# Thirty normalised layers over 16 streams: inverse roots of four streams at once on VectorE, GpSimd centres and scales

## The diff under test

The power on GpSimd goes. VectorE computes the inverse roots of four streams (32 values in each partition) together, in nine small instructions over three steps that stand between its statistics: variance plus epsilon, a first guess from the bits of the number, and Newton steps. VectorE no longer scales tiles. GpSimd subtracts the mean from four of a stream's eight tiles, waits for the roots of the stream's group of four, and scales all eight tiles in one instruction.

The copy behind the flip adds 1.0. For the four centred tiles the weights hold the bias divided by 128 on top: as the rows of a centred tile sum to zero and the columns of the weights do too, the added 1.0 brings in the bias alone. So one of the two bias products goes. For the other four tiles the added 1.0 meets the centred weights and adds nothing. The silu takes two streams with one instruction, in every other step. The statistics of a stream come one step later. Outside the iterations, the sums of the expert weights (the folds) change places in a later stage.

```diff
@@ -30,6 +30,7 @@
     H = E_W1.shape[2]
     HC = H // P
     TOKENS = B * N
+    BATCH, ROOT_OPS = 4, 9
 
     COUPLES = [(low, high) for low in range(NE) for high in range(low + 1, NE)]
     PAIRS = len(COUPLES)
@@ -99,7 +100,8 @@
 
         resid_all = sb("resid", [P, STREAMS, TILES, D])
         resid = [resid_all[:, s] for s in range(STREAMS)]
-        state = [sb(f"state{s}", [P, TILES, ROW]) for s in range(STREAMS)]
+        state_all = sb("state", [P, STREAMS, TILES, ROW])
+        state = [state_all[:, s] for s in range(STREAMS)]
         values = [t[:, :, 0:D] for t in state]
         turned_all = sb("turned", [P, 4, TILES, D])
         turned = [turned_all[:, j] for j in range(4)]
@@ -114,8 +116,10 @@
         x1_var = [sb(f"x1_var{j}", [P, TILES]) for j in range(4)]
         x1_rstd = [sb(f"x1_rstd{j}", [P, TILES]) for j in range(4)]
         shift = [sb(f"shift{j}", [P, 2, TILES]) for j in range(4)]
-        it_vars = [sb(f"it_vars{j}", [P, TILES]) for j in range(4)]
-        it_rstd = [sb(f"it_rstd{j}", [P, TILES]) for j in range(8)]
+        row_stats = sb("row_stats", [P, STREAMS, TILES // 2, 6])
+        it_rstd = sb("it_rstd", [P, STREAMS, TILES])
+        root_work = sb("root_work", [P, 4, BATCH * TILES])
+        root_var, root_square, root_term, root_guess = [root_work[:, j] for j in range(4)]
         row_vars = [sb(f"row_vars{j}", [P, TILES]) for j in range(4)]
         row_rstds = sb("row_rstds", [P, 4, 4, TILES])
 
@@ -177,9 +181,10 @@
 
         w_gnn0 = sb("w_gnn0", [P, GW])
         w_ffn = sb("w_ffn", [P, P])
+        w_ffn_and_bias = sb("w_ffn_and_bias", [P, P])
         w_mix = sb("w_mix", [P, 2, P])
         h_bias = sb("h_bias", [P, 3, GW], BF16)
-        bias_mv = [sb(f"bias_mv{j}", [P, 4, P], BF16) for j in range(2)]
+        bias_mv = [sb(f"bias_mv{j}", [P, P], BF16) for j in range(2)]
 
         def part(t, first, n):
             return t.rearrange("p t d -> p (t d)")[:, first:first + n]
...
@@ -376,8 +380,8 @@
 
         X_LAG, H_LAG, NUM_LAG, X1_LAG, H0_LAG = 1, 2, 3, 4, 5
         GNN0_SLOTS = STREAMS + H0_LAG + 1
-        SILU_LAG, STATS_LAG, SCALE_LAG, FLIP_LAG, EVAC_LAG = 1, 2, 5, STREAMS - 3, STREAMS - 2
-        POOL_TILES = 6
+        STATS_LAG, ROOT_LAG, FLIP_LAG, EVAC_LAG = 3, 7, STREAMS - 3, STREAMS - 2
+        CENTRED = TILES // 2
 
         PEEL_FROM, PEEL_EACH = STREAMS + 2, 3
         PEELED = PEEL_EACH * (GNN0_SLOTS - PEEL_FROM)
...
@@ -569,12 +573,15 @@
 
             def iteration(base):
                 for s in range(STREAMS):
-                    pool.wait_ge(it_var, base + (s + 1))
-                    nc.gpsimd.tensor_tensor(it_rstd[s % 8][:, :], it_vars[s % 4][:, :], minus_half[:, 0:TILES],
-                                            ALU.pow).then_inc(it_pow, 1)
-                    pool.wait_ge(it_pow, base + (s + 1))
-                    nc.gpsimd.tensor_tensor(values[s][:, 0:POOL_TILES, :], values[s][:, 0:POOL_TILES, :],
-                                            wide(it_rstd[s % 8][:, 0:POOL_TILES]), ALU.mult).then_inc(it_scaled, 1)
+                    pool.wait_ge(it_stats, base + (s + 1))
+                    rows = values[s][:, 0:CENTRED, :].rearrange("p (i h) d -> p i h d", h=2)
+                    nc.gpsimd.tensor_tensor(rows, rows, of_stats(row_stats[:, s], 1)[:, 0:CENTRED // 2, :].unsqueeze(3)
+                                            .to_broadcast([P, CENTRED // 2, 2, D]), ALU.subtract
+                                            ).then_inc(it_centred, 1)
+                    pool.wait_ge(it_root, base + (BATCH * (s // BATCH) + BATCH))
+                    pool.wait_ge(it_centred, base + (s + 1))
+                    nc.gpsimd.tensor_tensor(values[s], values[s],
+                                            wide(it_rstd[:, s, :]), ALU.mult).then_inc(it_scaled, 1)
 
             iteration(0)
             with pool.Fori(STREAMS, STEPS, STREAMS) as q:
@@ -725,6 +732,7 @@
             nc.vector.tensor_tensor(wr_c[:, :], wr[:, :], ring[2][:, 4, 0:NE], ALU.subtract)
             link(nc.vector.tensor_copy(crow[:, :, 0:D], bias_rows[:, :, 0:D]))
             link(nc.vector.tensor_tensor(crow[:, 1, 0:D], ring[3][:, 0, :], bias_rows[:, 1, 0:D], ALU.add))
+            link(nc.vector.scalar_tensor_tensor(w_ffn_and_bias[:, :], crow[:, 1, 0:D], 1.0 / D, w_ffn[:, :], ALU.mult, ALU.add))
             for piece in range(3):
                 link(nc.vector.tensor_copy(cpart[:, piece, :, :], crow))
                 if piece < 2:
@@ -734,8 +742,7 @@
                 nc.vector.tensor_copy(h_bias[row, :, :],
                                       cpart[row, piece, 0, :].unsqueeze(1).to_broadcast([1, 3, GW]))
                 for j in range(2):
-                    last = nc.vector.tensor_copy(bias_mv[j][row, :, :],
-                                                 cpart[row, piece, 1 + j, 0:D].unsqueeze(1).to_broadcast([1, 4, P]))
+                    last = nc.vector.tensor_copy(bias_mv[j][row, :], cpart[row, piece, 1 + j, 0:D])
             link(last)
             dve.wait_ge(prep_t, 3)
             nc.vector.tensor_copy(params[:, :, 0], ring[1][:, 4, 0:NE])
@@ -744,21 +751,54 @@
             link(nc.vector.tensor_scalar(fold[:, :], fold[:, :], 1.0 / D, None, ALU.mult))
             prep_ready[0] = chain[0]
 
+            def root(base, c, j):
+                before = 2 * base + (ROOT_OPS - 1) * c
+                v, square, term, guess = root_var, root_square, root_term, root_guess
+                if j == 0:
+                    dve.wait_ge(it_stats, base + (BATCH * c + BATCH))
+                    batch = slice(BATCH * (c % (STREAMS // BATCH)), BATCH * (c % (STREAMS // BATCH)) + BATCH)
+                    nc.vector.tensor_scalar(v.rearrange("p (s h) -> p s h", h=2),
+                                            row_stats[:, batch].rearrange("p s i (h e) -> p (s i) h e", h=2)[:, :, :, 2],
+                                            1.0 / D, EPS, ALU.mult, ALU.add).then_inc(it_newton, 1)
+                    return
+                dve.wait_ge(it_newton, before + j)
+                if j == 1:
+                    nc.vector.tensor_scalar(guess.bitcast(I32), v.bitcast(I32), -0.5, float(0x5f3759df), ALU.mult,
+                                            ALU.add).then_inc(it_newton, 1)
+                elif j == 2:
+                    nc.vector.tensor_tensor(square, guess, guess, ALU.mult).then_inc(it_newton, 1)
+                elif j == 3:
+                    nc.vector.tensor_tensor(term, square, v, ALU.mult).then_inc(it_newton, 1)
+                elif j == 4:
+                    nc.vector.scalar_tensor_tensor(square, term, -10.0 / 3.0, term, ALU.add, ALU.mult
+                                                   ).then_inc(it_newton, 1)
+                elif j == 5:
+                    nc.vector.scalar_tensor_tensor(guess, square, 5.0, guess, ALU.add, ALU.mult).then_inc(it_newton, 1)
+                elif j == 6:
+                    nc.vector.scalar_tensor_tensor(square, guess, -0.5 * 0.375 ** 3, guess, ALU.mult, ALU.mult
+                                                   ).then_inc(it_newton, 1)
+                elif j == 7:
+                    nc.vector.tensor_tensor(term, square, v, ALU.mult).then_inc(it_newton, 1)
+                else:
+                    at = BATCH * (c % (STREAMS // BATCH))
+                    nc.vector.scalar_tensor_tensor(it_rstd[:, at:at + BATCH, :].rearrange("p s t -> p (s t)"), term,
+                                                   1.5 * 0.375, guess, ALU.add, ALU.mult).then_inc(it_root, BATCH)
+
             def iteration(base, peeled=False, tail=False, slots=range(STREAMS)):
                 for k in slots:
-                    (n, s), (m, r) = stages([STATS_LAG, SCALE_LAG], k, base, peeled, tail)
+                    (n, s), = stages([STATS_LAG], k, base, peeled, tail)
+                    c, phase = (k - ROOT_LAG) // BATCH, (k - ROOT_LAG) % BATCH
+                    rooting = phase < ROOT_OPS // 3 and not (tail and c >= 0 or peeled and c < 0)
                     if n is not None:
                         dve.wait_ge(silu_done, n + 1)
-                        statistics(pair_stats[s % 4], values[s]).then_inc(it_stats, 1)
-                    if m is not None:
-                        dve.wait_ge(it_pow, m + 1)
-                        for t in range(POOL_TILES, TILES):
-                            last = nc.vector.tensor_scalar(values[r][:, t, :], values[r][:, t, :],
-                                                           it_rstd[r % 8][:, t:t + 1], None, ALU.mult)
-                        last.then_inc(it_scaled_v, 1)
-                    if n is not None:
-                        dve.wait_ge(it_stats, n + 1)
-                        variance(it_vars[s % 4][:, :], pair_stats[s % 4]).then_inc(it_var, 1)
+                    for i in range(TILES // 2):
+                        if n is not None:
+                            last = nc.vector.bn_stats(row_stats[:, s, i, :],
```

(63 more changed lines are left out.)

## The computation

```python
def _ln(x): return (x - x.mean(-1)) / sqrt(x.var(-1) + eps)

def _L0_ffn_ref(x, ln_w, ln_b, W, b):
    N_ITERS = 30
    def step(h, _):
        h = h + 0.01 * jnp.tanh(h)
        h = h * jax.nn.sigmoid(h)
        h = _layernorm(h, ln_w, ln_b)
        h = jnp.einsum('bsc,dc->bsd', h, W) + b
        return (h, None)
    x, _ = jax.lax.scan(step, x, None, length=N_ITERS)
    return x

# x, adj: (128, 128, 128) float32
x = x + _L0_gnn_ref(_layernorm(x), adj, ...)     # attention over each 128 x 128 graph
x = x + _L0_ffn_ref(_layernorm(x), ...)          # 30 iterations of the step above
x = x + _L1_gnn_ref(_layernorm(x), adj, ...)     # relu(x W0 + (adj x) W1 + bias)
x = x + _L1_ffn_ref(_layernorm(x), ...)          # 2 of 8 experts for each row, gelu
return x
```

## The kernel as it stood

| what | value |
|---|---|
| time, median of 3 executions | 2496.25 us (2487.27 to 2496.48) |
| span of the profiled execution | 2490.5 us |
| busy share of the span: TensorE (PE), VectorE (DVE), ScalarE (ACT), GpSimd (POOL) | 95%, 83%, 76%, 81% |
| the same between 700 and 1200 us, within the iterations | 99%, 100%, 96%, 98% |
| granted TensorE clock between 700 and 1200 us | 1.00 of full speed |
| ScalarE per stream: tanh (L1160), silu (L1163), copy (L1151), mean of one | 1037, 1068, 1012 ns |
| chain of waits that ended last, over the span | DVE 57%, PE 32%, issue 6% |

### Its profile

How to read it: one execution, slowest core, us unless ns; L and a number is a source line. 1 busy time by engine, 2 the same in 40 slices (tenths; PEclk the granted TensorE clock), 3 DMA queues, 4 the chain that set the end, 5 groups by cost and what they waited for, 6 DMA issues and landing times.

```text
span 2490.5 us, 61267 instructions
## 1 busy us (share of the span) xinstructions
PE 2377.8 (95%) x19696; PEld 2312.4 (93%) x19953; DVE 2070.8 (83%) x5803; ACT 1882.4 (76%) x2317; POOL 2019.4 (81%) x1718
## 2 busy tenths in 40 slices
PE   6929999999999999999999999999998899999999
PEld 6819999999999999999999999999988899999999
DVE  6999999999999999999999999996868344444443
ACT  3889999999999999999999999965554333333343
POOL 5869999999999999999999999996747644444444
PEclk9969999999999999999999999999989999999999
DMA  9200000000000000000000000011333555555554
GB/s 252 87 0 1 0 0 0 0 0 0 0 0 0 0 0 0 0 0 0 0 0 0 0 0 0 0 33 42 111 120 129 199 214 211 212 212 214 207 212 151
DMA packets 124232, 162.43 MB, mean 65 GB/s; under 512 B 14638, under 2 KB 77258, under 8 KB 124144
## 3 DMA queue, kind: packets, MB, share of 16 engines
q1 hardware_dynamic: 115056, 144.26, 17.3%
q0 software_dynamic: 9088, 17.14, 2.0%
HBM read 36.35 MB, written 24.58 MB: 24 GB/s over the span
## 4 chain that ended last, share of the span: by engine, by line
DVE 57%; PE 32%; issue 6%; ACT 2%; POOL 2%; DMA 1%; SPq 0%; DVEq 0%; POOLq 0%; ACTq 0%
DVE pair_stats L690 26%; DVE state L775 20%; PE psum L1514 10%; PE psum L1505 10%; DVE state L756 7%; PE psum L1327 5%; PE psum L1317 3%; DVE it_vars L694 2%; POOL sorted_rows L622 2%; ACT state L1168 1%; DVE x_stats L690 1%; PE psum L1476 1%; PE psum L1495 1%; DVE resid L802 1%; DVE state L771 1%
## 5 line engine op out<-in xcount | busy, mean ns | idle before, releaser
L1327 PEld LDWEIGHTS psum<-w_ffn,turned 128*128 128x128 f32 x7680 | 1009.7, 192 | 36.1
L1327 PE MATMUL psum<-w_ffn,turned 128*128 128x128 f32 x7680 | 1013.2, 275 | 12.8 <-issue 0.2
L573 POOL TENSOR_TENSOR it_rstd<-it_vars,minus_half 128x8 f32<-128x8 f32 x480 | 785.5, 1637 | 0.0
L576 POOL TENSOR_TENSOR state<-state,it_rstd 128x768 f32<-128x768 f32 x480 | 708.0, 1475 | 37.6
L690 DVE BATCH_NORM_STATS2 pair_stats<-state 128x6 f32<-128x256 f32 x1920 | 684.8, 416 | 0.0
L1317 PE MATMUL psum<-ident,state 128*128 128x128 f32 x4352 | 596.5, 281 | 55.0 <-DVE state L771 44.4
L775 DVE SCALAR_TENSOR_TENSOR state<-state,psum 128x1024 f32<-128x1024 f32 x464 | 560.4, 1208 | 0.7 <-ACT state L1160 0.4
L1317 PEld LDWEIGHTS psum<-ident,state 128*128 128x128 f32 x4352 | 478.5, 143 | 77.3 <-issue 59.8
L1163 ACT ACTIVATE state<-state 128x1024 f32<-128x1024 f32 x480 | 512.6, 1068 | 29.0 <-DVE state L771 9.1
L1151 ACT COPY turned<-psum 128x1024 f32<-128x1024 f32 x480 | 485.7, 1012 | 57.6 <-PE psum L1317 20.1
L1160 ACT ACTIVATE state<-psum 128x1024 f32<-128x1024 f32 x464 | 481.0, 1037 | 0.0
(11 more groups left out here) (236 smaller groups left out, 1854.1 us busy)
## 6 DMA issues: line engine op xcount, KB each, us to landing
adjT<-resid SPq DMA_DIRECT2D x312, 320.0 KB
resid<-in_x_dram SPq DMA_DIRECT2D x16, 512.0 KB, 7.3
state<-in_adj_dram SPq DMA_DIRECT2D x16, 512.0 KB, 7.2
adjT<-sorted_rows SPq DMA_DIRECT2D x91, 66.5 KB, 1.9
resid<-sorted_rows SPq DMA_DIRECT2D x65, 66.5 KB, 1.9
resid<-in_L_ffn_W_dram SPq DMA_DIRECT2D x16, 256.0 KB, 3.4
adjT_dram<-adjT SPq DMA_DIRECT2D x7, 512.0 KB, 4.7
adjT<-adjT_dram SPq DMA_DIRECT2D x7, 512.0 KB, 3.5
```

What stands on the lines that cost most here:

```text
L573: nc.gpsimd.tensor_tensor(it_rstd[s % 8][:, :], it_vars[s % 4][:, :], minus_half[:, 0:TILES], ALU.pow).then_inc(it_pow, 1)
L576: nc.gpsimd.tensor_tensor(values[s][:, 0:POOL_TILES, :], values[s][:, 0:POOL_TILES, :], wide(it_rstd[s % 8][:, 0:POOL_TILES]), ALU.mult).t ...
L1327: last = nc.tensor.matmul(dst[:, t, :], stationary(t), moving(t), start=bias is None and m == 0, stop=m == len(terms) - 1, skip_group_chec ...
```

## Timing with the edit

New time over old: 1.136, so slower.

The changed kernel takes 2831.19 us (median; 2830.19 to 2831.31) against 2494.13 us before on the same chip: a ratio of 1.136, 95% interval 1.134 to 1.137. It is slower by 337 us where 62 us less was forecast. Within the iterations VectorE is still the one engine that never idles, and the three others now have more room than before.

The account below looks back on a forecast made before the run. GpSimd was to set the pace: 1.90 us scaling plus 1.05 us centring, with one hand-over 3.0 to 3.05 us per step instead of 3.14; times 480 steps, 45 to 70 us saved. Forecast 2432 us, range 2408 to 2462.

Parts of the forecast that it names:

- the price of the nine operations: VectorE's nine small root operations per four streams: 0.16 us each, 0.36 us per stream at most.
- near 2.8 us: VectorE's step after dropping two scalings (0.67 us) and its variance (0.16 us) and gaining the nine small operations.
- The rest of the sum: Step times of the other engines: GpSimd 3.0 to 3.05 us as the pace, ScalarE 2.9 to 3.0, TensorE about 2.93.
- the hand-over from centring to scaling: On GpSimd, one hand-over per step, taking its 2.95 us of instructions to about 3.0 us.
- ScalarE, forecast at 2.9 to 3.0: ScalarE's step with one silu started instead of two, its three instructions overlapping at the seams: 2.9 to 3.0 us.
- TensorE, forecast at 2.93 us: TensorE's step after dropping one of two bias products, the next product starting 0.21 us after it: about 2.93 us.
- The way to end slower that was named: GpSimd drains a group of four before the next roots arrive: 1 us lost per group, 2535 us; slower had chance 0.06.

## Review

### Why the prediction was wrong

**The main cause.** VectorE's root operations were blocked by GpSimd. In the changed kernel GpSimd runs a multiplication or a subtraction on SBUF for 76% of the time (379 of 500 us). Five of the nine small operations of a group of four streams start under one of these, and each of the five ends only 0.03 to 0.05 us after it: three have two SBUF inputs, and two are of the tensor_scalar kind (one tensor and constants) from SBUF to SBUF. The five took 0.74 to 1.80 us instead of 0.17, and the nine 6.2 us instead of 1.5. VectorE was the engine that set the pace, so this went straight into the step: 3.86 us instead of 3.14. With sums over 32 values, which have one SBUF input, in the same nine places, the same waits and the same GpSimd (the roots not computed), the kernel took 2440.8 us instead of 2831.2: all of the 337 us that were lost and 53 us more. With the roots as they were and GpSimd's instructions cut to one tile each (the other tiles left as they are), it took 2354.0 us.

The Trainium skill, page "SBUF — State Buffer", section "SBUF: two separate sides", states a rule that fits: VectorE's second pair of SBUF ports is shared with GpSimd as "an exclusive lock, not a bandwidth split", taken for a whole instruction, and a VectorE operation needs it in a two-port mode or, against a GpSimd instruction that reads SBUF, with two SBUF inputs. The trace agrees for these instructions: the longest of the five took 1.80 us and ended 0.05 us after GpSimd's. With GpSimd's 1.91 us scaling cut into two instructions of 1.05 us, the longest operation fell below 0.93 us and the kernel to 2619.8 us, as a lock held to the end of an instruction would have it. That the two tensor_scalar operations ran in a two-port mode no run here shows.

**The step that failed: the price of the nine operations.** The prediction put them at 0.16 us each, "0.36 us per stream at most", and VectorE "near 2.8 us" a step. Measured: 6.17 / 4 = 1.54 us per stream. So VectorE stayed the engine that sets the pace, where GpSimd was to take over. The price came from the variance on VectorE in the kernel before:

```profile
1008.09 0.16 DVE L694 TENSOR_SCALAR it_vars<-pair_stats 128x8 f32<-128x8 f32 x1
```

There it fell, in each step between 300 and 1600 us, into the 1.64 us in which GpSimd raised 8 values to a power, and that instruction didn't lengthen it. The change took away just that power and left GpSimd, between its waits, with nothing but instructions that block. The row was right; the neighbour it was measured beside was gone.

**A row that could have told it.** In the kernel before, VectorE scaled two tiles per stream with two equal instructions. Timeline of the kernel before:

```profile
1006.42 1.47 POOL L576 TENSOR_TENSOR state<-state,it_rstd 128x768 f32<-128x768 f32 x1
```

a narrow window of the same, VectorE alone:

```profile
1007.49 0.48 DVE L756 TENSOR_SCALAR state<-state,it_rstd 128x128 f32<-128x128 f32 x1
```

and a piece of the chain of waits, in order of time:

```profile
1007.89 0.28 DVE state L756
```

The first of the two started under GpSimd's scaling, which ended at 1007.89 us, and ended at 1007.97 (0.48 us); the second, under the power, took 0.28 us. The mean of the line, 0.375 us, hid both.

**The rest of the sum held.** GpSimd was to become the pace at 3.0 to 3.05 us. With the sums in place of the roots, GpSimd waited for no other engine and its step was 3.06 us, and the 2440.8 us lie in the forecast's range of 2408 to 2462. Eight tiles took 1.91 us and four 1.05 us, as forecast; only the hand-over from centring to scaling was 0.14 us rather than 0.05. VectorE, forecast near 2.8 us, was busy 2.77 us per step in that run, and ScalarE, forecast at 2.9 to 3.0, 2.80. TensorE, forecast at 2.93 us, needed 2.87 where it alone set the pace (GpSimd's instructions cut to one tile each).

**The way to end slower that was named** was another one: GpSimd draining a group before the next roots arrive, put at a loss of 1 us per group and 3.22 us a step. (On top of the forecast's own 3.0 to 3.05 us, 1 us per group would make 3.25 to 3.30.) GpSimd did wait 3.3 us for each group's roots, which looks like that story. But with the same hand-over and the sums, which aren't blocked, the waits were gone, and with a light GpSimd a wait of 8 us per group cost nothing: the idle time was the result of late roots, not the loss itself.

### What to carry to other kernels

A price read off a row holds beside the neighbours it was measured with: before work goes to VectorE, look at what GpSimd runs at that moment and of what form the new operation is and how many of its operands lie in SBUF, and compare least and most of a line, not its mean. Moving the roots out of GpSimd made VectorE's operations wait for the very GpSimd instructions that the move made room for. Where such small operations must stay beside a busy GpSimd, sums and statistics with one SBUF input, and an operation with one of its two inputs in PSUM, kept their length here, while a tensor_scalar from SBUF to SBUF didn't; and shorter GpSimd instructions made the waits shorter (2831 to 2620 us by cutting one in two).

### What the runs showed of the hardware that was not expected

- A blocked VectorE operation shows in the profile as a long one, not as idle time: the 128 x 32 multiplication counts as 1.80 us busy beside 0.17 us for one of the same shape while GpSimd waits, and VectorE as 100% busy.
- Not every GpSimd instruction blocks for its whole length. In the kernel before, GpSimd's power on 8 values per partition ran from 1007.84 to 1009.48 us, and VectorE's variance, a tensor_scalar, ran from 1008.09 to 1008.25 us under it at 0.16 us (0.153 to 0.168 in 446 of them); the same form on four streams, under GpSimd's scaling of eight tiles, took 0.89 us in the changed kernel. VectorE's scaling of one tile took 0.28 us under the power and 0.48 us under GpSimd's scaling. The rule of a lock for the whole instruction, of the page "SBUF — State Buffer", section "SBUF: two separate sides", of the Trainium skill, would have had such operations wait until 1009.48; the measurement decides. What the power does differently no run here shows.
- Statistics (0.42 us before and after), sums of 32 values (0.16 to 0.19 us) and the 1.20 us operation with one operand in PSUM were not lengthened under GpSimd.
- In the changed kernel TensorE waited up to 2.2 us ahead of a flip, and its granted clock between 700 and 1200 us was 0.95 of full. Around one such wait, which ended at 1012.8 us, it was 1.00 until 1013 us, 0.50 (1.2 of 2.4 GHz) from 1014 to 1017 us, and 1.00 again from 1018 us. VectorE's chain of 15.4 us per group of four streams holds no piece of TensorE, so nothing shows that this cost time; with the scaling in halves, where TensorE waited up to 1.3 us, the clock was 1.00.
